# A graph network on one core: sharing out the building of one-hot rows between VectorE and ScalarE in the edge counts

### What is the reference?

```python
def _L0_gnn_ref(x, edge_index, weight, bias):
    n = x.shape[0]                                  # 1024
    adj = jnp.zeros((n, n), dtype=x.dtype)
    adj = adj.at[edge_index[0], edge_index[1]].set(1.0)
    adj = adj.at[edge_index[1], edge_index[0]].set(1.0)
    adj = adj + jnp.eye(n, dtype=x.dtype)
    deg = jnp.sum(adj, axis=1)
    dinv = 1.0 / jnp.sqrt(deg)
    adj = adj * dinv[:, None] * dinv[None, :]
    return adj @ (x @ weight) + bias

h = jnp.maximum(_layernorm(x, axis=-1), 0.0)
x = x + _L0_gnn_ref(h, edge_index, L0_gnn_weight, L0_gnn_bias)
...
```

### What does the change do?

Two rules on who makes what. Target groups: DVE made groups 0, 4, 8, 12, 16 (five of 19); it now makes 0, 1, 4, 7, 10, 13, 16 (seven), ACT the other twelve. Source tiles of the second half: ACT made the last tile of each set (38 of 152); it now makes every sixth tile (25 of 152), wherever in its set that falls, and DVE the other 127. The waits of TensorE follow the new counts. The arithmetic, the ring and the matmuls are as before.

```diff
         def by_dve(g):
-            return g % 4 == 0
+            return g == 0 or g % 3 == 1
+
+        def src_by_act(half, t):
+            return half == 1 and t % 6 == 5
...
-                for k in range(SET - half):
+                for k in range(SET):
                     t = n * SET + k
+                    if src_by_act(half, t):
+                        continue
                     dve.tensor_scalar(src_hot[at % HOT_RING][:, k, :], node_no[:, half * HALF:(half + 1) * HALF],
                                       src_f[:, t:t + 1], None, ALU.is_equal).then_inc(src_set, 1)
...
-            def src_hots(n):
-
-                at = SETS + n
+            def src_hots(t):
+
+                at = SETS + t // SET
                 act.wait_ge(hot_used, at - HOT_RING + 1)
-                t = n * SET + SET - 1
-                away = far[n % 2].rearrange("p t n -> p (t n)")[:, 0:HALF]
+                away = far[t // 6 % 2].rearrange("p t n -> p (t n)")[:, 0:HALF]
                 act.activation(away, node_no[:, HALF:], ACT.Abs, bias=src_f[:, t:t + 1], scale=-1.0).then_inc(far_set, 1)
-                act.wait_ge(far_set, OCT * made + n + 1)
-                act.activation(src_hot[at % HOT_RING][:, SET - 1, :], away, ACT.Relu, bias=front_one[:, 0:1], scale=-1.0).then_inc(src_set_act, 1)
+                act.wait_ge(far_set, OCT * made + t // 6 + 1)
+                act.activation(src_hot[at % HOT_RING][:, t % SET, :], away, ACT.Relu, bias=front_one[:, 0:1], scale=-1.0).then_inc(src_set_act, 1)

             act.wait_ge(code_step, 7)
-            for n in range(HOT_RING):
-                src_hots(n)
+            mine = [t for t in range(TILES) if src_by_act(1, t)]
+            for t in mine:
+                if t < HOT_RING * SET:
+                    src_hots(t)
             act.wait_ge(half_summed, 1)
...
-            for n in range(HOT_RING, SETS):
-                src_hots(n)
+            for t in mine:
+                if t >= HOT_RING * SET:
+                    src_hots(t)
...
-                    pe.wait_ge(src_set, SET * (n + 1) if half == 0 else SET * SETS + (SET - 1) * (n + 1))
-                    if half:
-                        pe.wait_ge(src_set_act, n + 1)
+                    by_other = sum(src_by_act(half, t) for t in range((n + 1) * SET))
+                    pe.wait_ge(src_set, SET * (half * SETS + n + 1) - by_other)
+                    if by_other:
+                        pe.wait_ge(src_set_act, by_other)
```

### What did one profiled run look like?

How to read it: one execution, slowest core, us unless ns; L and a number is a source line. 1 busy time by engine, 2 the same in 40 slices (tenths; PEclk the granted TensorE clock), 3 DMA queues, 4 the chain that set the end, 5 groups by cost and what they waited for, 6 DMA issues and landing times. The chain is left out here.

```text
span 1574.1 us, 19539 instructions
## 1 busy us (share of the span) xinstructions
PE 1444.5 (92%) x5495; PEld 782.3 (50%) x5495; DVE 1014.1 (64%) x1968; ACT 615.4 (39%) x1531; POOL 846.3 (54%) x1009
## 2 busy tenths in 40 slices
PE   5987778979999999997998998999999979999995
PEld 3873224756666666675444444444444334434441
DVE  8868965549888888886744022689634248994341
ACT  2458994447777777772100111553000036310000
POOL 3777751147777777751043000347577725557774
PEclk9999999999999999998999999999999999999999
DMA  7000040044444444461900000149977724776776
GB/s 267 22 26 30 28 36 18 21 114 123 128 123 124 124 122 122 124 194 41 341 1 1 1 0 1 54 175 342 335 210 209 203 55 160 256 278 197 210 209 184
DMA packets 139354, 204.92 MB, mean 130 GB/s; under 512 B 72608, under 2 KB 74144, under 8 KB 139296
## 3 DMA queue, kind: packets, MB, share of 16 engines
q0 software_dynamic: 40832, 124.59, 27.0%
q1 hardware_dynamic: 98144, 79.54, 16.2%
q10 hardware_dynamic: 320, 0.07, 0.0%
HBM read 147.31 MB, written 56.83 MB: 130 GB/s over the span
## 5 line engine op out<-in xcount | busy, mean ns | idle before, releaser
L1587 DVE SCALAR_TENSOR_TENSOR counts_by_dst<-ps,comp,counts_by_dst 128x512 f32<-128x512 f32 x336 | 222.3, 743 | 32.4 <-ACT counts_by_src L1632 30.8
L1672 PE MATMUL ps<-basis,h_cols 128*128 128x512 f32 x512 | 223.6, 599 | 1.5 <-PEq L1267 1.5
L1166 ACT ACTIVATE hot_y<-hot,slot 128x128 f32<-128x128 f32 x608 | 184.9, 388 | 0.1
L1063 POOL DMA_INDIRECT h_cols<-up_table,nodes x152 | 147.9, 973 | 44.0 <-issue 22.8
L1228 PEld LDWEIGHTS ps<-hot_y,msg 128*128 128x128 f32 x1216 | 158.8, 196 | 21.2 <-issue 1.0
L764 POOL TENSOR_TENSOR rstd<-rstd,minus_half 128x1 f32<-128x1 f32 x32 | 17.4, 542 | 271.5 <-DVE rstd L755 271.5
L1228 PE MATMUL ps<-hot_y,msg 128*128 128x128 f32 x1216 | 161.4, 276 | 0.0
L1672 PEld LDWEIGHTS ps<-basis,h_cols 128*128 128x128 f32 x512 | 98.4, 193 | 124.8 <-issue 121.5
L1114 DVE TENSOR_TENSOR counts_by_dst<-counts_by_dst,ps 128x1024 f32 x77 | 94.0, 1221 | 46.6 <-PE ps L1230 46.4
L1230 PE MATMUL ps<-hot_y,msg 128*128 128x384 f32 x304 | 123.5, 488 | 0.0
L1542 POOL DMA_INDIRECT counts_by_src<-rel_table,list_rows x96 | 91.2, 950 | 52.7 <-issue 25.9
(11 more groups left out here) (302 smaller groups left out, 2561.8 us busy)
## 6 DMA issues: line engine op xcount, KB each, us to landing
rel_table<-counts_by_dst SPq DMA_DIRECT2D x16, 1024.0 KB, 6.2
rel_table<-counts_by_dst SPq DMA_DIRECT2D x8, 1280.0 KB, 6.5
rel_table<-counts_by_src SPq DMA_DIRECT2D x4, 2048.0 KB
basis<-in_L_gnn_basis SPq DMA_DIRECT2D x8, 1024.0 KB, 11.1
rel_table<-counts_by_dst SPq DMA_DIRECT2D x8, 768.0 KB, 3.5
edge_slots<-zeros SPq DMA_DIRECT2D x10, 512.0 KB, 4.7
hidden<-edge_slots SPq DMA_DIRECT2D x76, 64.0 KB, 2.4
weights<-in_L_gnn_W SPq DMA_DIRECT2D x4, 1024.0 KB, 14.0
```

What stands on the lines that cost most here:

```text
L1063: pool.indirect_dma_start(out=G[:, r, q, :], out_offset=None, in_=v.up_table, in_offset=bass.IndirectOffsetOnAxis(ap=nodes[r][:, q:q + 1], ...
L1166: last = act.activation(hot_y[b][:, q, m, :], hot[r][:, q, :], ACT.Copy, scale=slot[r][:, q, 4 + m:5 + m])
L1587: dve.scalar_tensor_tensor(row, ps[:, 4 * (t % 2) + b, :], comp[:, layer, k:k + 1], row, ALU.mult, ALU.add).then_inc(dve_mix, 1)
L1672: last = pe.matmul(ps[:, 4 * (t % 2) + b, :], hT[:, k, t * P:(t + 1) * P], basis[:, b, k, :], start=(k == 0), stop=(k == KT - 1))
```

### How fast was the old version?

| | |
|---|---|
| median of 3 runs | 1573.73 us (1573.67 to 1574.66) |
| profiled execution | 1575.8 us, span 1574.1 us |
| busy | PE 1444.5, DVE 1014.1, ACT 615.4, POOL 846.3 us |
| counting stage | first L708 matmul 134.5 us, first half ends 184.7 us, second ends 240.6 us |
| next block starts | 244.1 us |

### What did the forecast say?

DVE was taken to pace the first half, ACT the second, and the slot meta load to bound the new end. 4.9 us usable, less 2.2 for scatters and 0.2 for TensorE idling, gave 2.5 us faster: 1571.2 us, range 1569.0 to 1573.4.

### Did it help?

The kernel needs nearly the same time, 0.17% less.

The median is 1572.72 us (1571.04 to 1575.51, 19 runs) against 1575.61 us for the kernel before in the same series (1573.3 to 1577.37, 19 runs): ratio 0.9983, 95% interval 0.9976 to 0.9990. The change makes the kernel about 2.9 us faster, 0.17%. The profiled spans are 1574.1 and 1571.1 us. (The three runs behind the time before that is shown above are the second, third and seventh fastest of these 19.)

A forecast was written before the change was run, and what follows sets the result against it.

The forecast's parts named there:

- Who paces each half: Counts stage: DVE paces the first half at 0.318 us a source tile, ACT the second at 1.36 us a set.
- The counts' own gain: Second half: a set costs DVE 1.05 us instead of 1.36 of ACT; 10.6 us less over 34 sets, about 9 net.
- the second half's start moved back by 1.9 us at most: Between the halves: an added target group delays the first half about 1 us, two more source tiles add 0.6.
- The load as the new end: Block's end: slot meta lands about 238.2 us, so the next start is not before about 239.2; 4.9 us are left.
- The scatters: Ahead of the slot meta load: scatters starting with DVE's target groups take 2.02 us, not 0.97; cost 0 to 3.4, taken 2.2.
- a load more than 5 us later: Slower case: every added group falls on a scatter's start, slot meta over 5 us later; about 1574.5 us, slower 0.03.
- The phase repeats: DVE's target groups against scatters: a spacing of 24 source tiles equals six scatter periods of 1.27 us.
- TensorE's idle time: Before the next block: TensorE idles longer, which costs 0.2 us.
- The sum: Whole kernel: 4.9 - 2.2 - 0.2 = 2.5 us faster, just within 0.2%.

### Why was the prediction right, and which of its steps missed?

**The main cause.** The change is 2.9 us faster because it shortens the counts by 10 us at a place where only the first 5 us of it can be used, and then moves the thing it runs into. Before, the block ended with the counts at 243.2 us, about 5 us after a load of the slot meta had landed. Afterwards the counts are done at 233.1 us and the block waits for that load, which is issued 2.7 us later than before and lands at 241.0; the next block starts at 242.1 us instead of 244.1. With the load taken out of this block the changed kernel took 1566.5 us and the start came at 234.4; the same move without the change gave 1576.2 us, within 0.1% of the kernel before.

**Who paces each half: right.** The prediction said that VectorE sets the pace of the first half and ScalarE that of the second. After the change VectorE runs its 113 remaining source tiles of the second half in one stretch of 35.60 us, 0.315 us each (0.314 was taken). With only the two added target groups the kernel was slower, ratio 1.0014, although all 9.6 us of TensorE's waits for ScalarE's groups had gone; they had been slack in front of VectorE. TensorE waited 12.0 us for VectorE instead. The first half took 0.8 us longer by the groups, and in that profile another 1.5 us with TensorE's clock at its lower level at the stage's start.

**The counts' own gain: right to a microsecond.** Forecast were copies done near 234 us instead of 243, with the second half's start moved back by 1.9 us at most. Measured: 233.1, and VectorE's copies between the halves began 1.3 us later (188.15 against 186.84).

**The load as the new end: right.** The prediction allowed 4.9 us of the gain because the load of the slot meta lands at 238.2 us and the next block needs about 1 us more. After the change SyncE waits 12.6 us for the load and then 0.8 us for the others. The next start was 1.2 us behind the landing and not 1.0, so this term was 0.2 us too kind.

**The scatters: the mechanism right, and shown; the size 0.5 us too small.** The prediction took 2.2 us, out of 0 to 3.4, for scatters that begin with one of VectorE's target groups and take 2.02 us instead of 0.97. The load was issued 2.7 us later; a load more than 5 us later, which would have made the kernel slower, did not come about. The phase repeats: 24 source tiles take 7.62 us, six scatters 7.62, so four scatters in a row began within 0.04 us of a group's start. But that is no property of the new spacing: at the old one of 32 tiles the last two groups met a scatter in the same way, at 163.16 and 174.38 us. What the change added is the number of groups that do, four instead of two. These two are 2.1 us of the cost; besides, two scatters that began later within a group took 1.75 and 1.76 us, where before one took 1.29. With each of these groups put one source tile later in VectorE's order than the one ahead of it, and the work of every engine unchanged, the scatters took 1.03 us, the load was issued 3.9 us earlier and the kernel took 1569.5 us. With the old target groups and only the source tiles shared anew, the load came 3.4 us earlier than in the changed kernel. (Both are counted from VectorE's first target group, as the stage began 1.4 to 1.5 us earlier in those two profiles.) The Trainium skill, "SBUF — State Buffer", section "Who interferes with whom", has a VectorE instruction with two SBUF inputs contend with GpSimd instructions that read SBUF; these traces agree, with the 2.02 us. The same section infers that such an instruction does not stall descriptor generation for a DMA. GpSimd's indirect DMA as a whole was held up here by up to 1.05 us, and that measurement decides; which part of it waits the traces do not show.

**TensorE's idle time: this step missed, in sign as well.** The prediction charged 0.2 us for TensorE's longer wait ahead of the next block. TensorE idles 11.6 us there now (3.6 before), and yet the next block runs faster in this profile: at the same ScalarE instruction, 34 us into it, the lead over the kernel before has grown from 2.0 to 2.75 us (275.41 against 278.16). Busy time and granted clock from the next block's start, the kernel before and then the changed one:

```profile
244.00:246.00 2.00, 1.82 (x9) 1.85 (x10) 0.00 (x0) 0.00 (x0) 1.79 (x2) 0.50 0.23 67
246.00:248.00 2.00, 2.00 (x10) 1.96 (x9) 0.62 (x1) 1.25 (x3) 0.20 (x1) 0.50 0.38 105
248.00:250.00 2.00, 2.00 (x4) 0.71 (x3) 1.97 (x4) 0.98 (x2) 0.00 (x0) 0.57 0.56 168
```

```profile
242.00:244.00 2.00, 1.83 (x9) 1.86 (x10) 0.00 (x0) 0.00 (x0) 1.80 (x2) 0.50 0.25 71
244.00:246.00 2.00, 2.00 (x10) 1.95 (x9) 0.63 (x1) 1.26 (x3) 0.19 (x1) 0.50 0.53 146
246.00:248.00 2.00, 2.00 (x5) 0.76 (x4) 1.97 (x4) 0.97 (x2) 0.00 (x0) 0.94 0.42 124
```

The clock is at its lower level, 1.2 GHz, when the block begins in both. Before it stays there until about 249.7 us, 5.6 us into the block; now until 246.2, 4.1 us into it. The 1.5 us less at half speed are worth the 0.75 us. But the change is not shown to be the reason. Over the profiles of all seven kernels, full speed came 3.2, 3.8, 5.6 and 5.9 us into the block where TensorE had idled 3.6 us, 3.2 us into it after 4.9, 6.0 after 8.7 and 4.1 after 11.6. The length of the idle time did not set the price, and what did stays open.

**The sum.** Forecast 4.9 - 2.2 - 0.2 = 2.5 us, measured 2.9. In the two profiles 4.9 - 2.7 for the scatters - 0.2 for the end of the block gives the 2.0 us by which the next block starts earlier, and the clock adds 0.75. The profiled spans differ by 3.0; the remaining 0.25 us was not followed, as the lead wanders, 1.8 us at 740 us and 3.0 at the end. So the path was right, but the closeness of the sum is in part luck: the scatters and the end of the block cost 0.7 us more than taken, and the clock 0.95 less. The predicted time of 1571.2 us also lies 1.5 below the measured one, mostly because the 1573.7 us that the gain was taken from was 1.9 below the median of the 19 runs.

### What carries over to other kernels?

Before shortening one engine's work, list for the end of its stage every other chain that must be done there, with the time at which each is done: the distance to the next one is all that can be gained. Look also at what the shift of work does to that next chain, here an engine that was never the bottleneck and sat two steps ahead of a DMA. Waits that a trace puts down to one engine (9.6 us on ScalarE) may be slack in front of another that never pauses; the one without gaps sets the pace. When two profiles are compared, count from an event that both have at the start of the stage: here the stage began up to 1.5 us apart. And where two engines contend in a periodic pattern, the order of the same instructions can be worth more than their split: 3.9 us on the load here.

### What did the runs show of the hardware that was not expected?

- The delay of a scatter follows the phase: it is what is left of VectorE's 1.21 us instruction when the scatter begins, less about 0.13 us. A start 0.04 us after the instruction's costs 1.05 us, 0.29 us after it 0.78 (129.66 against 129.37 us in the changed kernel), 0.77 us after it 0.32 (141.16 against 140.39 us in the kernel before), 1.02 us after it 0.06. A scatter already under way is not held up: the one at 125.71 us, with the group at 125.76, took 0.97.
- Beside the source tiles, one SBUF input each, most scatters took 0.96 or 0.97 us, but not all. In the second half of the kernel with the old split and the load moved, where VectorE paused after every three tiles, 14 scatters in a row from 201.5 us on began 0.3 to 0.4 us after the first of three tiles and took 1.01 to 1.09 us. They kept the 1.36 us step of the sets instead of their own 1.27.
- The granted clock at the stage's start differs between profiles for the same instructions: at 134 to 135 us it was 1.00 in the kernel before, in the changed one and in the one with the source tiles alone, and 0.50 in the other four. VectorE's target group for tiles 32 to 39, which comes behind a wait for TensorE's first matmuls, began 14.6 us after its first group in the three at full clock, 16.1 to 16.3 us after it in three of the others, and 18.5 us in the kernel with the groups shifted, where the low level lasted from 127.4 to 137.6 us. So it was worth 1.5 to 3.9 us there; why it differs stays open.
